# A four-layer transformer kernel with another order of work in TensorE's and ScalarE's pipeline slots

### Which function is being tuned?

```python
x = x + _L0_attn_ref(_layernorm(x, axis=-1), ...)   # causal attention, 16 heads of 16, top-k of the scores
x = x + _L0_ffn_ref(_layernorm(x, axis=-1), ...)    # 256 -> 1024, butterfly, gelu, butterfly, 1024 -> 256
x = x + _L1_attn_ref(_layernorm(x, axis=-1), ...)   # linear attention with running sums, then a layer norm
x = x + _L1_ffn_ref(_layernorm(x, axis=-1), ...)    # 8 experts of 256 -> 256 -> 256, one is taken for each row
...
        scores = (jnp.einsum('bihk,bjhk->bhij', qh_re, kt_re) + jnp.einsum('bihk,bjhk->bhij', qh_im, kt_im)) / math.sqrt(dh)
        scores = scores * jnp.exp(log_decay)[None, None, :, :]
        scores = jnp.where(tril[None, None, :, :], scores, -jnp.inf)
        attn = jax.nn.softmax(scores, axis=-1)
        kk = max(1, math.ceil(EPS2 * N))             # 50 of 1024 keys
            vals, _ = jax.lax.top_k(attn, kk)
            thresh = vals[..., -1:]
            mask = (attn >= thresh).astype(attn.dtype)
            masked = attn * mask
            attn = masked / jnp.maximum(masked.sum(-1, keepdims=True), 1e-09)
        out = jnp.einsum('bhij,bjhd->bihd', attn, v).reshape(B, N, D)
        return out @ Wo
```

### Which lines change?

Within a slot TensorE did: maxima, values, scores, turned scores, flag, stage products, closing transposes. It now does: maxima, scores, flag, stage products, values, turned scores, closing transposes. On ScalarE a slot did: counts, norms, copy of the maxima, exponentials, last count, evictions of the stage products, evictions of the transposes. The exponentials now stand behind the evictions of the stage products. `ring_marks`, which numbers the fillings of the ring, follows the new order.

```diff
@@ ring_marks
         if own and n % G == 0 and 0 <= n - G < HEADS:
             count += 1
             marks["max", n // G - 1] = count
+        count += sum(middle.get(r, 0) for r, _ in stages_at(n, own, older))
+        count += sum(q_middle.get(q, 0) for q, _ in qstages_at(n, own))
         if own and 0 <= n - LAG < HEADS:
             count += len(chunks(n - LAG))
             marks["turned", n - LAG] = count
-        count += sum(middle.get(r, 0) + last.get(r, 0) for r, _ in stages_at(n, own, older))
-        count += sum(q_middle.get(q, 0) + q_last.get(q, 0) for q, _ in qstages_at(n, own))
+        count += sum(last.get(r, 0) for r, _ in stages_at(n, own, older))
+        count += sum(q_last.get(q, 0) for q, _ in qstages_at(n, own))
@@ TensorE
                     for n in slots(own, older):
                         if own and n % G == 0 and 0 <= n - G < HEADS:
                             turn_max(n)
-                        if own and 0 <= n - PV_LAG < HEADS:
-                            values(n - PV_LAG)
                         if own and 0 <= n + S_AHEAD < HEADS:
                             score(n + S_AHEAD)
-                        if own and 0 <= n - LAG < HEADS:
-                            score_turned(n - LAG)
                         if own and H <= n + 1 < HEADS:
                             count_far(n + 1)
                         for r, t in stages_at(n, own, older):
                             middle(r, t)
                         for q, t in qstages_at(n, own):
                             q_middle(q, t)
+                        if own and 0 <= n - PV_LAG < HEADS:
+                            values(n - PV_LAG)
+                        if own and 0 <= n - LAG < HEADS:
+                            score_turned(n - LAG)
                         for r, t in stages_at(n, own, older):
                             last(r, t)
@@ ScalarE
-                        if own and 0 <= n - LAG < HEADS:
-                            exps(n - LAG)
                         for head, j in (counts_in(n, 1) if own else []):
                             count(head, j)
                         for r, t in stages_at(n, own, older):
                             middle(r, t)
                         for q, t in qstages_at(n, own):
                             q_middle(q, t)
+                        if own and 0 <= n - LAG < HEADS:
+                            exps(n - LAG)
                         for r, t in stages_at(n, own, older):
                             last(r, t)
```

### What did one profiled run look like?

How to read it: one execution, slowest core, us unless ns; L and a number is a source line. 1 busy time by engine, 2 the same in 40 slices (tenths; PEclk the granted TensorE clock), 3 DMA queues, 4 the chain that set the end, 5 groups by cost and what they waited for, 6 DMA issues and landing times. The chain is left out here.

```text
span 4473.0 us, 71395 instructions
## 1 busy us (share of the span) xinstructions
PE 3736.4 (84%) x22928; PEld 3069.4 (69%) x22928; DVE 3304.4 (74%) x8998; ACT 2454.3 (55%) x5244; POOL 1532.7 (34%) x3759
## 2 busy tenths in 40 slices
PE   2378998998678898999867888899976799989997
PEld 1267777777556777777755777778764677777886
DVE  5977778884587788888378777888828777888851
ACT  0256567664256666676225666666623566676642
POOL 2254334431244443332114444433212543344210
PEclk8567778667767777776666777667766677786677
DMA  3000000000000000000000000000000000000000
GB/s 104 1 1 4 4 4 4 1 2 5 3 4 1 4 4 4 4 3 1 5 3 4 4 4 3 2 4 2 2 6 3 1 4 4 4 4 1 2 2 3
DMA packets 23915, 24.87 MB, mean 6 GB/s; under 512 B 6278, under 2 KB 22679, under 8 KB 23450
## 3 DMA queue, kind: packets, MB, share of 16 engines
q1 hardware_dynamic: 13198, 12.11, 0.9%
q10 hardware_dynamic: 10252, 7.38, 0.6%
HBM read 15.30 MB, written 4.19 MB: 4 GB/s over the span
## 5 line engine op out<-in xcount | busy, mean ns | idle before, releaser
L698 PEld LDWEIGHTS ps_o<-v,probs 128*128 128x128 f32 x4608 | 770.4, 254 | 205.7 <-ACT probs L897 135.0
L698 PE MATMUL ps_o<-v,probs 128*128 128x17 f32 x4608 | 800.4, 312 | 132.2 <-ACT probs L897 110.0
L889 ACT ACTIVATE signs<-scores,limit 128x256 bf16<-128x256 f32 (+6 forms) x896 | 743.4, 830 | 265.0 <-POOL limit L1038 109.9
L897 ACT ACTIVATE probs<-ring 128x512 f32<-128x512 f32 (+3 forms) x768 | 373.4, 486 | 746.5 <-PE ring L677 712.4
L1216 DVE MAX8 tops<-rest 128x8 f32<-128x256 f32 (+6 forms) x896 | 741.9, 828 | 30.9
L1038 POOL TENSOR_SCALAR limit<-sums,step_size,limit 128x1 f32<-128x1 f32 x448 | 201.5, 450 | 1250.1 <-ACT signs L889 1250.1
L676 PE MATMUL ring<-qT,kT 128*128 128x128 bf16 x2304 | 430.6, 266 | 117.1 <-issue 109.9
L677 PE MATMUL ring<-identb,drop 128*128 128x128 bf16 x2304 | 434.7, 268 | 0.0
L1165 DVE TENSOR_SCALAR_CACHE_REDUCE scores<-sring 128x512 f32<-128x512 f32 (+3 forms) x768 | 401.1, 545 | 41.3 <-PE sring L650 38.1
L676 PEld LDWEIGHTS ring<-qT,kT 128*128 128x128 bf16 x2304 | 285.4, 124 | 181.2 <-issue 163.1
L889 ACT ACTIVATE signs<-scores,first_limit 128x256 bf16<-128x256 f32 (+6 forms) x448 | 371.1, 828 | 64.8 <-DVE scores L1165 14.8
(11 more groups left out here) (193 smaller groups left out, 7180.6 us busy)
## 6 DMA issues: line engine op xcount, KB each, us to landing
w<-in_W ACTq DMA_DIRECT2D x2, 2048.0 KB, 11.1
X<-in_x SPq DMA_DIRECT2D x32, 128.0 KB, 2.1
out<-X SPq DMA_DIRECT2D x32, 128.0 KB, 1.7
down_rows<-in_W_con ACTq DMA_DIRECT2D x1, 1024.0 KB, 5.7
up_rows<-in_W_expT SPq DMA_DIRECT2D x1, 1024.0 KB, 11.4
w_qkv<-in_WqkvT SPq DMA_DIRECT2D x1, 768.0 KB
down_tree<-in_down_tree ACTq DMA_DIRECT2D x1, 512.0 KB
up_tree<-in_up_tree SPq DMA_DIRECT2D x1, 512.0 KB
```

The source lines that it names most:

```text
L698: last = nc.tensor.matmul(ps_o[:, h, :], probs[:, pv[0] % NP, j * P:(j + 1) * P], k["v0"][:, kt, h, :], start=(kt == 0), stop=(kt == t))
L889: nc.scalar.activation(signs[:, 0:width], scores[:, n % NS, 0:width], ACT.Sign, bias=at, scale=-1.0, accum_out=sums[:, n % NR, j:j + 1]).t ...
L897: nc.scalar.activation(probs[:, ex[0] % NP, 0:cw], ps[:, 0:cw], ACT.Exp, scale=1.0 / SCALE)\
```

### How long did it take before?

| | |
|---|---|
| time, median of 3 runs | 4473.59 us (4465.28 to 4477.45) |
| the profiled execution's own time | 4474.75 us |
| its span | 4473.0 us |
| TensorE matmul (PE) busy | 3736.4 us, 84% |
| TensorE weight load (PEld) busy | 3069.4 us, 69% |
| VectorE (DVE) busy | 3304.4 us, 74% |
| ScalarE (ACT) busy | 2454.3 us, 55% |
| GpSimd (POOL) busy | 1532.7 us, 34% |
| mean granted TensorE clock | 0.712 of full speed |

### What was predicted before the run?

TensorE was taken to bound long rows, VectorE and chains between engines short ones. Waits removed (110, 30 and 20 us, together 160) less 90 us newly exposed gave 70 us faster: 4404 us, range 4300 to 4540.

### Faster or slower?

New time over old: 1.0059, so slower.

The changed kernel took 4496.87 us against 4471.92 us of the kernel before (medians of 7 runs each): a ratio of 1.0059, with a 95% interval from 1.0045 to 1.0074. It is slower by 0.6%, about 25 us. The forecast was 4404 us, faster by 70 us.

A forecast was written before the change was run, and what follows sets the result against it.

The forecast's parts named there:

- The waits that were to vanish: TensorE's turned scores would wait about 110 us less, its values 30 us less, VectorE for expert products 20 us less.
- The waits that were to come: On TensorE, between a closing transpose and the product that reads it: about 0.4 us each, taken as 90 us in all.
- the list of what the move exposes: Only closing transposes on TensorE, with just the next slot's scores before the product that reads them: 90 us lost.
- 160 us of expected gain: Waits removed at TensorE's turned scores (110 us), at its values (30 us) and at VectorE's expert products (20 us).
- the sum itself: Over the whole kernel, 160 us of removed waits less 90 us of new ones: 70 us faster.
- The way to the other side: ScalarE, meeting the corrected limit's wait between two counts, runs late; pairs cost about 1 us, time about 4570 us; slower: 0.33.
- the forecast's 256 pairs: Closing transpose and next product on TensorE, 8 pairs in each of 32 row tiles, about 0.4 us exposed at each.

### Why was the prediction wrong?

**What the time went to.** The change was forecast to make the kernel 70 us faster and made it 25 us slower (4496.87 us against 4471.92 us). The main cause is the mask's buffer, held through a long stage product. The changed order puts a slot's stage products ahead of its turned scores, and with five mask buffers VectorE can write a mask only when the turned scores of one slot back have been exponentiated. VectorE waited 280.1 us in total for a buffer where it had not waited at all. A sixth buffer, and nothing else, took the changed kernel from 4496.87 to 4463.88 us, while the same sixth buffer left the kernel before where it was (4475.66 us, ratio 1.0013). Putting back behind the turned scores only the products of one stage, stage 12 (10.5 us in most row tiles, once in each; 148.9 of the 280.1 us stood in the slot after it), gave 4461.16 us. Either edit makes good more than the 25 us that were lost. The waits for the buffer behind other stages' products, 148.0 us, stayed in that last run and cost no time that can be seen. So the two runs together point to the wait behind stage 12, and not to the 280.1 us as a whole.

**The waits that were to vanish** did vanish. The forecast had about 110 us of the weight loads' 163.1 us at the turned scores go, and that wait fell to 2.4 us, that of the matmuls there from 109.9 to 2.1 us. It had the values wait 30 us less for exponentials, and their matmuls' wait fell by 46 us. It counted 20 us for VectorE's wait for the expert products, which fell by 117.5 us.

**The waits that were to come** between a closing transpose and the next product, put at 90 us, were sized well as waits. The matmuls' waits for ScalarE's evictions of transposes (normalised rows, attention rows, queries and keys, gates) sum to 49.9 us before and 132.0 us after: 82 us more.

**The step that failed is the list of what the move exposes**, which held only those pairs of a closing transpose and the next product. It asked of each product only what comes before it, and not what the work that it overtakes gives back. Delaying the turned scores delays the exponentials and with them the release of the masks' buffers; that term was left out. Further waits of TensorE were left out. In the kernel before they were short:

```profile
PE sring L647 <- DVE scores L1165: 47.5, 16, 5.7
...
PE dring L592 <- DVE scratch L1129: 23.4, 14, 2.4
...
PE dring L684 <- POOL far L1042: 7.1, 4, 2.5
```

The wait for the flag, which now comes earlier in the slot, rose from 7.1 to 64.6 us. The waits for VectorE rose from 23.4 to 79.6 us in front of the output projection, whose bank VectorE must first empty of an earlier query-key product, and from 47.5 to 78.4 us at the scores' banks. Together they grew by 145 us, against 160 us of expected gain. They stand against that gain, but not all of them are the 25 us of loss: with a sixth buffer the waits for the flag (71.4 us) and at the scores' banks (98.7 us) were longer still, and the loss was gone.

**The second step that failed is the sum itself**: it took each wait's fall as time won. With six buffers in the changed kernel the wait at the turned scores is gone and VectorE waits for no buffer, and the kernel is only 7 us faster than before, not 70. TensorE's idle time, span less busy, is 769.7 us there against 736.6 us before, so even these 7 us are not idle time saved: TensorE's busy time is 3692.7 us against 3736.4 us with the same matmuls, and why is not shown. With scores ahead of values as the only edit of the kernel before, the matmuls' waits fell by 10 us at the turned scores and by 49 us at the values and rose by 77 us at the scores, and the time stayed within 0.2%. TensorE fills two banks of scores that VectorE must empty, and in that run a wait that was removed at one place of a slot turned up at another.

**The way to the other side** that the forecast named was ScalarE running late, because it now meets the wait for the limit that GpSimd corrects between two counts with no exponentials in between. It did occur as a wait (336.4 and 7.0 us for the two corrected limits, where it was 92.4 and 109.9 us), but it is not the loss: with six buffers the first wait was still 352.0 us and the loss was gone. Nor did each pair cost the 1 us that it named; 82 us over the forecast's 256 pairs are 0.3 us each. Moving that count behind the exponentials cut the wait to 153.6 us, raised the other to 159.6 us and made the kernel 9% slower. The measured time lies within the stated 4300 to 4540 us, but that range reached to both sides of the kernel before, and the time came out on the slower side by a way that the forecast did not name.

**What stays open**: by which wait VectorE's 6.2 us behind each stage 12 became time. TensorE's wait for VectorE in front of the output projection was only the nearest candidate: with stage 12 put back it stayed at 74.9 us although the time came back. The time also came back in two ways: with six buffers mostly as busy time of TensorE (3715.8 to 3692.7 us, idle 779.3 to 769.7 us), with stage 12 put back as idle time (779.3 to 724.3 us, busy 3736.4 us). And which waits eat the remaining 63 us of the expected gain with six buffers was not tried one by one. Against the kernel before, those for evictions of transposes are 122 us longer there (172.4 us), the one for the flag 64 us and the one at the scores' banks 51 us.

### What carries over to other kernels?

When work is moved ahead of other work on an engine, list what the overtaken work releases, and count for each buffer how many slots lie between its release and its next use: here there was one, and a product of 10.5 us went into it. Do not count a removed wait as time won before reading what the same engine waits for next: here the wait at the turned scores went, 163.1 us at its weight loads, and the kernel became slower. And where counts feed a chain over several engines, as here to the flag, be slow to put them behind work that itself waits on another engine: here that made the kernel 9% slower than the one before.

### What did the runs show of the hardware?

The granted clock of TensorE in one and the same row tile differed when only the order had changed. The stretch is row tile 4 (the fifth) of the second batch, from its first row maxima to those of the next row tile; the columns are the stretch, its length, the busy time of each engine with its instructions, the granted clock, the DMA share and GB/s. First the kernel before, then the changed one:

```profile
1620.18:1751.18 131.00, 120.08 (x759) 98.97 (x758) 106.31 (x272) 86.34 (x184) 52.45 (x126) 0.72 0.01 3
```

```profile
1629.53:1769.94 140.41, 126.35 (x759) 105.00 (x759) 107.88 (x274) 87.04 (x185) 55.21 (x131) 0.67 0.01 3
```

The 759 matmuls took 6.3 us more of busy time at 0.67 than at 0.72, mixes of 1.2 and 2.4 GHz. Over the whole span the clock is 0.712 before and 0.710 after in the profiled executions, so a comparison of single row tiles would have misled. With six buffers the same stretch ran at 0.67 too, in 137.30 us. Among the seven executions of the changed kernel time and clock go together, from 4485.86 us at 0.713 to 4510.40 us at 0.701; which follows from which is not shown. The clock alone does not make the loss: with stage 12's products put back the kernel took 4461.16 us at 0.702 to 0.710.

During the products of stage 12 the engine stood at 1.2 GHz in both kernels, though the profile counts it as busy throughout. The kernel before and then the changed one, the same columns:

```profile
1728.20:1738.70 10.50, 10.50 (x51) 10.50 (x50) 8.98 (x22) 4.34 (x9) 3.21 (x8) 0.50 0.01 2
```

```profile
1743.10:1753.60 10.50, 10.50 (x51) 10.50 (x50) 7.50 (x18) 3.16 (x7) 2.75 (x8) 0.50 0.01 2
```

The Trainium skill's page "TensorE: Matmul & The Clock Gate", section "What's actually happening", names 1.2 GHz as the clock of an idle or cold engine; these rows have it for 10.50 us of an engine that the profile has as busy, and here the rows decide.
